# Four-task mixture of experts: the order of work at the first chunk edge, the operands that the gate products wait for, and the size of the first loads

## The edit

Five parts. At the start, the first left operand (A11 of x) is loaded in two and W11 in four pieces of 256 KB, issued in turn by SyncE and ScalarE; each is rounded by ScalarE and subtracted by VectorE, and TensorE waits for the piece that its k slice needs. At the first edge VectorE adds and weighs C12 ahead of the sums of x, which then follow in turn with C21's weighing. There, the low parts of S2 and S3 go to GpSimd, and S4 (its high and its low part) is made in the next step. ScalarE makes the high parts in the new order. At every edge the gate products wait for the low parts of A11, A12, S3 and A22 instead of all; VectorE waits for the sum S4 before it copies their result.

```diff
--- before.py
+++ after.py
@@ -39,11 +39,15 @@
 QUARTERS = 4
 OF_W11, OF_W21, OF_W12, OF_W22, OF_T2, OF_T3, OF_NEXT_W21 = range(7)
 PLACE = {W11: OF_W11, T1: OF_W12, W22: OF_W22, T2: OF_T2, T3: OF_T3}
+
+LEFT, RIGHT = range(2)
+FIRST_PIECES = ((LEFT, 0), (RIGHT, 0), (RIGHT, 1), (LEFT, 1), (RIGHT, 2), (RIGHT, 3))
+FIRST_FOR_K = tuple(FIRST_PIECES.index((RIGHT, k)) + 1 for k in range(4))
 LEFT_OF_QUARTER = ((A11, A21), (A12, A22), (A11, A21), (A12, A22))
 
-LEFT_ORDER = ((A11, A21, A12, A22, S1, S2, S4, S3),) + (tuple(range(7)),) * 3
-LOW_BY_POOL = ((S3,), (A22, S4), (A22, S4), (A22, S4))
-LOW_BY_DVE = ((A11, A21, A12, A22, S1, S2, S4),) + ((A11, A12, S1, S2, S3),) * 3
+LEFT_ORDER = ((A21, A12, A22, S1, S2, S4, S3), (A11, A12, S1, A22, S2, S3, S4)) + (tuple(range(7)),) * 2
+LOW_BY_POOL = ((S3,), (A22, S2, S3), (A22, S4), (A22, S4))
+LOW_BY_DVE = ((A21, A12, A22, S1, S2, S4), (A11, A12, S1, S4)) + ((A11, A12, S1, S2, S3),) * 2
 
 
 def mmoe_kernel(nc, x, we, wg, wt1, wt2, out):
@@ -119,8 +123,10 @@
         tower_banks = [*bank_b[0], *bank_a, *bank_e, *bank_b[1]]
 
         raw_in = {b: sem(f"raw_in{b}") for b in (*range(RING), OF_NEXT_W21)}
-        half_in = sem("half_in")
-        x0_in = [sem(f"x0_in{q}") for q in range(4)]
+        first_in = {piece: sem(f"first_in{piece[0]}{piece[1]}") for piece in FIRST_PIECES}
+        first_high_made = sem("first_high_made")
+        first_low_made = sem("first_low_made")
+        x0_in = {q: sem(f"x0_in{q}") for q in range(1, 4)}
         x_in = [sem(f"x_in{kh}") for kh in range(2)]
         wg_in = sem("wg_in")
         wt2_in = sem("wt2_in")
@@ -206,11 +212,11 @@
         came, heads, lows, lows_by_dve = {}, [0], [0], [0]
         loads = dict.fromkeys(raw_in, 0)
         for m in range(RIGHTS):
-            if not summed(m):
+            if m and not summed(m):
                 loads[slot(m)] += 16 if m < EXPERT_RIGHTS else P // B * 16
                 came[m] = loads[slot(m)]
-            heads.append(heads[m] + high_pieces(m))
-            lows.append(lows[m] + (0 if low_on_dve(m) else pieces(m)))
+            heads.append(heads[m] + (high_pieces(m) if m else 0))
+            lows.append(lows[m] + (pieces(m) if m and not low_on_dve(m) else 0))
             lows_by_dve.append(lows_by_dve[m] + low_on_dve(m))
 
         def opens(S, k):
@@ -278,8 +284,24 @@
         def wait_seen(engine, S, k, h):
             engine.wait_ge(bank_read, relus[S, k, h])
 
+        def first_piece(of, at):
+            tile, some = (gated[:, 0, :, 0:HALF_ROWS], 2) if of == LEFT else (raw[0][:, :, :], 1)
+            high, low = (left_high[A11], left_low[A11]) if of == LEFT else (right_high[0], right_low[0])
+            k = slice(at * some, (at + 1) * some)
+            return tile[:, k, :], high[:, k, :], low[:, k, :]
+
+        def first_piece_in(engine, of, at):
+            tile = first_piece(of, at)[0]
+            if of == LEFT:
+                source = x[0, :, at * 2:at * 2 + 2, 0:HALF_ROWS]
+            else:
+                source = we[0, :, at:at + 1, :]
+            engine.dma_start(tile, source).then_inc(first_in[of, at], 16)
+
         def wait_low(engine, m, piece=None):
-            if low_on_dve(m):
+            if m == OF_W11:
+                engine.wait_ge(first_low_made, len(FIRST_PIECES))
+            elif low_on_dve(m):
                 engine.wait_ge(low_by_dve, lows_by_dve[m + 1])
             else:
                 engine.wait_ge(low_made, lows[m + 1] if piece is None else lows[m] + piece + 1)
@@ -305,13 +327,7 @@
                 return we_rows[at * P:(at + 1) * P, kh * KQ * N:(kh + 1) * KQ * N]
 
             def first_load(o):
-                quarter = we_quarter(0, o)
-                if o == OF_W11:
-                    some = KQ * N // 2
-                    sp.dma_start(flat(raw[o])[:, 0:some], quarter[:, 0:some]).then_inc(half_in, 16)
-                    sp.dma_start(flat(raw[o])[:, some:], quarter[:, some:]).then_inc(raw_in[o], 16)
-                else:
-                    sp.dma_start(flat(raw[o]), quarter).then_inc(raw_in[o], 16)
+                sp.dma_start(flat(raw[o]), we_quarter(0, o)).then_inc(raw_in[o], 16)
 
             def load(m):
                 b = slot(m)
@@ -384,11 +400,11 @@
                 if S >= 0 and S % PAIRS == PAIRS - 1:
                     gated_to_dram(S, i)
 
-            load_x0(0, 0)
-            first_load(OF_W11)
+            for of, at in FIRST_PIECES[0::2]:
+                first_piece_in(sp, of, at)
             load_x0(0, 1)
+            first_load(OF_W21)
             load_x0(1, 0)
-            first_load(OF_W21)
             load_x0(1, 1)
             first_load(OF_W12)
             sp.dma_start(wg_raw, wg).then_inc(wg_in, 16)
@@ -545,7 +561,7 @@
                                max_dma_last_dim=KQ * N * 4
                                ).then_inc(spare_sum[j], 16)
 
-            for m in range(FIRST):
+            for m in range(1, FIRST):
                 right_lows(m)
             add_w12(1, T1)
             right_lows(operand(1, W11))
@@ -572,7 +588,10 @@
                 if S < ALL_STEPS and S % STEPS == 0:
                     if m == operand(S, T2):
                         left_lows(S // STEPS, A22)
-                    if m == operand(S, T3):
+                        if S == STEPS:
+                            left_lows(1, S2)
+                            left_lows(1, S3)
+                    if m == operand(S, T3) and S > STEPS:
                         left_lows(S // STEPS, S4)
                 right_lows(m)
                 if m == operand(STEPS, T4):
@@ -590,9 +609,7 @@
                     act.wait_ge(job_done, used(m - RING))
                 for piece in range(high_pieces(m)):
                     k = slice(piece * some, (piece + 1) * some)
-                    if m == 0 and piece == 0:
-                        act.wait_ge(half_in, 16)
-                    elif summed(m):
+                    if summed(m):
                         wait_sum(act, *step_of(m))
                     else:
                         act.wait_ge(raw_in[slot(m)], came[m])
@@ -601,9 +618,9 @@
 
             def w11_negative(S):
                 m = operand(S, W11)
-                act.wait_ge(raw_in[slot(m)], came[m])
+                if S:
+                    act.wait_ge(raw_in[slot(m)], came[m])
                 if S == 0:
-                    act.wait_ge(half_in, 16)
                     to = slots[OF_T2]
                 else:
                     to = slots[PLACE[T1]]
@@ -640,7 +657,7 @@
                 elif c:
                     act.wait_ge(x_in[0 if j == A11 else 1], c * 16)
                 else:
-                    act.wait_ge(x0_in[{A11: 0, A21: 1, A12: 2, A22: 3}[j]], 16)
+                    act.wait_ge(x0_in[{A21: 1, A12: 2, A22: 3}[j]], 16)
                 nc.scalar.activation(left_high[left_of(j)][:, :, :], x_blocks(c)[j], ACT.Copy
                                      ).then_inc(left_high_made, 1)
 
@@ -707,11 +724,15 @@
                 first_relu(C22, 1)
                 right_highs(operand(1, T2))
 
-            left_highs(0, A11)
-            right_highs(OF_W11)
+            for of, at in FIRST_PIECES[1::2]:
+                first_piece_in(act, of, at)
+            for of, at in FIRST_PIECES:
+                whole, high_part, _ = first_piece(of, at)
+                act.wait_ge(first_in[of, at], 16)
+                nc.scalar.activation(high_part, whole, ACT.Copy).then_inc(first_high_made, 1)
             left_highs(0, A21)
+            right_highs(OF_W21)
             left_highs(0, A12)
-            right_highs(OF_W21)
             left_highs(0, A22)
             right_highs(OF_W12)
             act.wait_ge(wg_in, 16)
@@ -735,6 +756,8 @@
                     next_left(S, 1)
                 copy_p5(S, 0)
                 copy_p5(S, 1)
+                if S == STEPS:
+                    left_highs(1, S4)
                 if S >= STEPS:
                     right_highs(at + 2)
                     next_left(S, 2)
@@ -759,16 +782,20 @@
                     right_highs(at + 5)
                 else:
                     right_highs(at + 5)
-                    for j in range(1, 5):
-                        next_left(S, j)
+                    next_left(S, A12)
                 for h in range(2):
                     act.wait_ge(c12_added, step(S, h))
                     relu_of(bank_e[h])
-                next_left(S, 5)
+                if S >= STEPS:
+                    next_left(S, 5)
                 for h in range(2):
                     act.wait_ge(job_done, job(S, 6, h))
                     relu_of(bank_b[S % 2][h])
-                next_left(S, 6)
+                if S < STEPS:
+                    for j in (S1, A22, S2, S3):
+                        next_left(S, j)
+                else:
+                    next_left(S, A22)
                 right_highs(at + 6)
             for g in range(JOBS - PRODUCTS):
                 gt_highs(g + PRODUCTS)
@@ -798,13 +825,17 @@
```

(38 more changed lines are left out.)

## The program it belongs to

```python
# x (2048, 1024), We (8, 1024, 1024), Wg (4, 8, 1024), Wt1 (4, 512, 1024), Wt2 (4, 512), all float32
expert_out = relu(einsum('bd,ehd->bhe', x, We))
gate = softmax(einsum('bd,ted->bet', x, Wg), axis=1)
gated = einsum('bhe,bet->bht', expert_out, gate)
h1 = relu(einsum('bht,tkh->bkt', gated, Wt1))
out = einsum('bkt,tk->bt', h1, Wt2)
```

## Where the time went without the edit

| | |
|---|---|
| median time | 1633.3 us (1632.93 to 1635.02, 3 runs) |
| profiled execution, time / span | 1633.24 / 1631.5 us |
| mean granted TensorE clock | 0.996 |
| TensorE matmul busy | 1604.5 us, 98% |
| TensorE weight loads busy | 1328.8 us, 81% |
| VectorE busy | 1202.6 us, 74% |
| ScalarE busy | 800.3 us, 49% |
| GpSimd busy | 1096.4 us, 67% |
| full pace, 1290 to 1310 us | 90 matmuls of 512 columns in 20.0 us, 0.222 us each |

### Its profile

One profiled execution on the slowest core, in us unless ns is written; L12 is line 12 of the kernel. 1 busy time (PEld: TensorE's weight loads), 2 busy tenths in 40 slices (PEclk: granted clock), 3 DMA queues, 4 the chain that ended last, 5 costly groups with the idle time before them and its releaser, 6 DMA issues.

```text
span 1631.5 us, 18916 instructions
## 1 busy us (share of the span) xinstructions
PE 1604.5 (98%) x7120; PEld 1328.8 (81%) x7120; DVE 1202.6 (74%) x1618; ACT 800.3 (49%) x882; POOL 1096.4 (67%) x323
## 2 busy tenths in 40 slices
PE   7999999969999999999999999999999999999999
PEld 6888888858888888888888888888888888888887
DVE  6888888887667779876687798766667869566651
ACT  5566656645555555555555564555556323122210
POOL 5777888968888888988888888888888402020000
PEclk9999999989999999999999999999999999999999
DMA  6888988777667655755685547659756695334320
GB/s 249 269 245 251 355 265 268 253 229 248 213 251 276 214 193 194 253 205 187 241 300 201 189 170 266 208 200 293 275 184 198 192 223 144 102 85 116 91 65 2
DMA packets 114412, 341.16 MB, mean 209 GB/s; under 512 B 9360, under 2 KB 77072, under 8 KB 77328
## 3 DMA queue, kind: packets, MB, share of 16 engines
q1 hardware_dynamic: 111728, 321.06, 58.5%
q0 software_dynamic: 2592, 18.88, 6.0%
HBM read 273.81 MB, written 71.34 MB: 212 GB/s over the span
## 4 chain that ended last, share of the span: by engine, by line
PE 94%; DVE 3%; issue 2%; DMA 0%; ACT 0%; POOL 0%; SPq 0%; DVEq 0%
PE bank_b L786 17%; PE bank_b L790 17%; PE bank_b L788 17%; PE bank_e L786 9%; PE bank_e L790 9%; PE bank_e L788 9%; PE bank_a L786 5%; PE bank_a L790 5%; PE bank_a L788 5%; DVE gated L1029 1%; DVE left_low L971 1%; PE bank_b L843 1%; PE bank_b L845 1%; DVE x_raw L966 0%; DMA raw<-we 0%
## 5 line engine op out<-in xcount | busy, mean ns | idle before, releaser
L522 POOL TENSOR_TENSOR right_low<-raw,right_high 128x2048 fp32r<-128x2048 f32 (+1 forms) x251 | 967.3, 3874 | 318.6 <-ACT right_high L599 318.2
L786 PE MATMUL bank_b<-right_high,left_high 128*128 128x512 f32 x1280 | 498.4, 389 | 0.0
L788 PE MATMUL bank_b<-right_low,left_high 128*128 128x512 f32 x1280 | 498.1, 389 | 0.0
L790 PE MATMUL bank_b<-right_high,left_low 128*128 128x512 f32 x1280 | 498.0, 389 | 0.0
L599 ACT ACTIVATE right_high<-raw 128x2048 fp32r<-128x2048 f32 (+1 forms) x239 | 401.2, 1695 | 54.9 <-PE bank_e L790 43.9
L790 PEld LDWEIGHTS bank_b<-right_high,left_low 128*128 128x128 f32 x1280 | 240.3, 188 | 50.0
L788 PEld LDWEIGHTS bank_b<-right_low,left_high 128*128 128x128 f32 x1280 | 240.3, 188 | 49.7
L786 PEld LDWEIGHTS bank_b<-right_high,left_high 128*128 128x128 f32 x1280 | 240.3, 188 | 49.7
L1029 DVE SCALAR_TENSOR_TENSOR gated<-bank_a,gate,gated 128x512 f32<-128x512 f32 x384 | 256.9, 742 | 2.1 <-ACT bank_a L648 1.8
L786 PE MATMUL bank_e<-right_high,left_high 128*128 128x512 f32 x640 | 250.8, 392 | 5.7 <-DVE gated L1029 5.7
L788 PE MATMUL bank_e<-right_low,left_high 128*128 128x512 f32 x640 | 250.2, 391 | 0.0
(11 more groups left out here) (70 smaller groups left out, 1427.7 us busy)
## 6 DMA issues: line engine op xcount, KB each, us to landing
raw<-spare SPq DMA_DIRECT2D x96, 1024.0 KB, 4.8
raw<-we SPq DMA_DIRECT2D x93, 1024.0 KB, 5.3
blocks<-gated SPq DMA_DIRECT2D x32, 1024.0 KB, 8.7
x_raw<-blocks SPq DMA_DIRECT2D x256, 128.0 KB, 2.8
spare<-x_raw SPq DMA_DIRECT2D x18, 1024.0 KB, 6.0
spare<-raw SPq DMA_DIRECT2D x11, 1024.0 KB, 7.0
raw<-wt SPq DMA_DIRECT2D x32, 256.0 KB, 6.0
raw<-we POOLq DMA_DIRECT2D x7, 1024.0 KB, 8.3
```

The source lines that it names most:

```text
L522: nc.gpsimd.tensor_tensor(right_low[b][:, k, :], slots[slot(m)][:, k, :], right_high[b][:, k, :].bitcast(F32), ALU.subtract).then_inc(low_ ...
L786: nc.tensor.matmul(bank[:, :], lhs_high[:, k, :], right_high[b][:, k, :], start=opens and k == 0, stop=False, skip_group_check=not opens)
L788: nc.tensor.matmul(bank[:, :], lhs_high[:, k, :], right_low[b][:, k, :], start=False, stop=False, skip_group_check=not opens)
L790: last = nc.tensor.matmul(bank[:, :], lhs_low[:, k, :], right_high[b][:, k, :], start=False, stop=k == KQ - 1, skip_group_check=not opens)
```

## On the chip

Change in run time: -0.72%.

The changed kernel took 1622.13 us (median, 1620.56 to 1623.45), the kernel before 1633.67 us beside it: ratio 0.9928, interval 0.9911 to 0.9945. The change gains 11.5 us where 20.7 had been forecast, and the time lies above the range of 1608 to 1621. The profiled spans are 1620.7 and 1631.5 us.

The account below looks back on a forecast made before the run. TensorE, working 98% of the span, was taken to set the time. Edge 16, start 4 and later gates 1.6 make 21.6 us, less one or two; predicted 1613 us, range 1608 to 1621.

Parts of the forecast that it names:

- the start: Kernel start: smaller pieces over two issuing queues bring the first matmul near 5.8 us; gain 3.5 to 4 us.
- The edge itself: First edge, 330 to 366 us: two waits shrink and the clock stays up; 5.3 + 6.0 + 3.1 + 1.8 = 16 us.
- the wait of 5.3 us: First edge: TensorE's wait for the C12 bank goes when C12 is weighed first; 5.3 us.
- the gate products' wait: First edge: needing only S3's low part, ready near 345.4 us, it shrinks from 7.1 to about 1.1; 6.0 us.
- the clock no longer falls there: First edge: 26 matmuls take 5.8 instead of 8.9 us and gate products regain 1.8; 3.1 + 1.8 us.
- one or two us for the clock and for GpSimd's three low parts: Deduction from 21.6 us: low clock after the short wait, and GpSimd making three left lows before T2's low.
- one block of 9.85 us: First edge, kernel before: four sums hold VectorE 9.85 us from 329.1, ahead of the C12 additions and weighing.
- feared GpSimd only for its own work: Strongest opposing case: late S3 and T2 lows bring the edge's stalls back on GpSimd with low clock, giving 1634 us.
- The later gates: Two later edges: the gates stop waiting for S4; 0.8 us each, 1.6 in all.

## Looking back

### Why the prediction got the direction right and the size wrong

The change made the kernel 11.5 us faster where 20.7 had been forecast. The gain is made at the first edge, 15.2 us in the trace: TensorE's waits of 5.3 and 7.1 us there became none and 2.0, and the clock stayed up. The forecast failed because its sum stopped there: the steps right behind the edge took 7.5 us back, and the start kept 1.9 us of the 4 it was priced at.

**The edge itself: right.** The prediction was that C12 weighed first takes away the wait of 5.3 us, that the gate products' wait shrinks from 7.1 to about 1.1 us, that the clock no longer falls there, and that this is 16 us in all. In the trace of the changed kernel the first wait is gone, the second is 2.0 us, the clock stands at 1.00, and the lead over the kernel before grows from 1.9 us in step 1 to 17.1 us at the first job behind the gate products: 15.2 us. That is the best of the executions at hand; in the five others with the changed edge it was 13.4 to 13.9 us, in one of them because the clock fell behind the 2.0 us, in the others as TensorE waited 0.7 to 1.2 us for S1's low part, which the forecast had no term for, and 2.3 to 2.4 us at the gate products.

**What comes behind the edge: wrong, and here the forecast failed.** The sum ended at the gate products and took the lead reached there as kept. It allowed one or two us for the clock and for GpSimd's three low parts, and had no term for what VectorE's sums and low parts meet at their new place, nor for the stores. In fact 7.5 of the 17.1 us were given back within the next 58 us, by two causes.

- *Step 8, 3.8 us.* The change puts S4's sum behind C21's weighing and S4's low part behind the softmax, and more of the low parts on GpSimd. There GpSimd is busy without a pause (335.9 to 363.4 us), and an instruction of VectorE with both operands in SBUF stood still until the GpSimd instruction under way had ended: 5.07 us for a sum that took 1.2 with GpSimd idle, and 4.01 us for it when it was cut down to 8 columns. Both ended with the GpSimd instruction beside them, the full sum 1.1 us behind it. ScalarE's relu waited 5.2 us for VectorE, and TensorE waited 1.6 us for a copy of ScalarE's and 1.2 us for S4's low part. With GpSimd's subtractions of this step cut in two and nothing else, the sum took 2.84 us and the low part 3.31, and both of these waits went; that run still gained nothing by the end of step 8. Another sum, S1's, stood beside two of the halved subtractions for 4.6 us (1.2 in the changed kernel), and TensorE waited 1.1 us for S1's low part behind it. Later VectorE waited 1.9 us for another store, and TensorE 1.4 us for VectorE. The prediction had taken the four sums as one block of 9.85 us and feared GpSimd only for its own work; the row was one sum of 6.3 us, which ended at 335.4, behind GpSimd's subtraction that ended at 334.3, and three of 1.2.
- *Step 9, 3.7 us.* The store of chunk 0's last accumulators stood in SyncE's queue behind loads that wait for GpSimd's low parts; issued at 359.2, it landed at 378.0. In the kernel before VectorE began that weighing at 379.3 and did not have to wait for it. In the changed kernel it came earlier, waited 4.4 us, and its lateness ended as a wait of 1.8 us of TensorE at 399.7, with a stretch at half the clock behind it (0.50 from 402 to 404 us, the 1.2 GHz level), which cost a further 1.8 us. With the four stores issued ahead of those loads, nothing was lost in step 9: the lead was 14.1 us before it and behind it, and 14.7 in chunk 2. The loss comes and goes with VectorE's wait for the store: step 9 lost 3.7, 2.4 and 0.4 us in the executions where that wait was 4.4, 4.8 and 2.7 us, and nothing in the three with the stores issued early. The loss is not in proportion to the wait; the fall of the clock came in the first of them alone.

With both mended (stores early and halved subtractions) nothing was given back: lead 15.1 us behind the edge, 16.3 at the end, 1618.0 us beside 1634.1 for the kernel before. All of its timed runs (1616.9 to 1618.8) lie below all of the changed kernel's (1620.6 to 1623.5), so the whole is clear of the spread. The parts are less so. The early stores alone gave 3.7 us in step 9 of the trace and 2.5 in the medians of separate rounds (1619.6 us against 1622.1, with a spread of 4.8); the halving on top of them gave 1.0 in the span and 1.5 in the medians, about as much as the timed runs spread.

The Trainium skill, page "GPSIMD Engine Reference", section 1 (Specifications), says that GpSimd's SBUF interfaces are shared with VectorE, with contention for VectorE instructions that have two inputs in SBUF. The traces agree, and show its form here: a wait to the end of the GpSimd instruction, 4.01 us for 8 columns, and in the two runs with halved subtractions, for one sum of 4.6 us, to the end of a second. The weighing, which has one operand in PSUM, kept its 742 ns in both kernels.

On the store: from 359 to 378 us the transfers of SyncE's queue took 73% of the DMA engines' time and one of GpSimd's queue 26.5%, so that they were busy throughout, and the store took 18.9 us where the median of its kind is 9.3. The Trainium skill, page "Trainium Kernel Development and Optimization", section Key Constraints, says that transfers issued from all queues run on the same 16 DMA engines and interleave; the trace agrees with that, but no run here measured the store with the other transfers taken away.

**The start: too high, and mostly not kept.** The forecast was a first matmul at 5.8 us and 3.5 to 4 us kept. It came at 7.1: ScalarE began with the piece of x at 5.05 us and with that of W11 at 5.59, where data had been expected at 4.3. Of 3.0 us of lead 1.1 were lost at step 1, where ScalarE rounds T1 at 55.6 us in both kernels: the load that sums into it was issued 1.2 us earlier (39.6 against 40.7) and landed no earlier. That is no fixed time: with the same start in six other executions T1 was there at 54.4 to 56.3 us, and 1.2 to 2.8 us of lead were kept. With the start alone changed, 0.8 us were left at the end of the span and 1.45 us in the medians, as that edge's two long waits grew from 7.1 and 5.3 to 8.6 and 5.8 us. How much of it the changed edge passes on was not measured apart.

**The later gates: right in kind.** 0.8 us had been forecast at each of the two; the lead grew by 0.6 at both (9.6 to 10.2 to 10.8).

In sum, forecast: 4 + 16 + 1.6, less one or two. Found: 1.9 + 15.2 - 3.8 - 3.7 + 1.2 = 10.8 us of span, 11.5 in the medians.

### What to carry to other kernels

When a wait of 15 us goes, ask what the engines behind it will now meet 15 us earlier: here a store that nobody had had to wait for, and an in-order queue that issued it late. Before an instruction of VectorE with two SBUF operands is moved, look at what GpSimd does at its new place, and price it at its own time and the rest of that GpSimd instruction. Shorter GpSimd instructions made that wait shorter in two places here (5.07 to 2.84 us, 5.52 to 3.31) and moved another sum into one (1.2 to 4.6), so look at every sum again after such a cut. A lead read at the same matmul in both traces shows where a gain is made and where it is given back, even when the total looks plausible.

### What the runs showed of the hardware

- VectorE's sum of 8 columns took 4.01 us beside a GpSimd subtraction, the full sum of 1024 columns 1.2 us without one. A row of the timeline that merges several instructions hides this.
- How long a VectorE instruction stands beside GpSimd's differs from execution to execution, ahead of any edit: the low part of a left operand that VectorE began at 323.5 us took 3.89 us in the changed kernel and 5.46 (begun at 323.6) in the one with the cut-down sum. That this makes the spread of the timed runs is possible, but was not tested.
- A short wait of TensorE was not followed by the same clock each time: after 1.8 us that ended at 399.7 the clock fell to 0.50, and after 2.0 us that ended at 343.5 in the run with early stores, while after 2.0 us ending at 344.3 in the changed kernel, and after 2.1 us ending at 400.3 in the run with halved subtractions alone, it stayed at 1.00. The fall at the gate products cost the run with early stores about 1.5 us (their first 36 matmuls took 5.9 us instead of 4.4).
- The summing load of step 1 was issued 1.2 us earlier and its data were there no earlier (55.6 us in both kernels); it took 14.8 to 16.5 us from issue to landing over the eight kernels' traces, for a reason that was not tested.
